# Attention on one Trainium2 core: the order of the maximum tile and the weighing within a slot of TensorE

**Profiler page.** The page is one execution under the profiler, slowest core; times in us unless marked ns, Lnnn a source line. Parts: engine busy times, 40 slices in busy tenths (PEclk is TensorE's granted clock), DMA queues, the critical chain, the costliest instruction groups (busy, mean ns, idle before and its releaser), DMA issues.

```text
span 1556.9 us, 52126 instructions
## 1 busy us (share of the span) xinstructions
PE 1460.5 (94%) x22428; PEld 942.3 (61%) x22428; DVE 1257.2 (81%) x1927; ACT 936.0 (60%) x1358; POOL 480.7 (31%) x647
## 2 busy tenths in 40 slices
PE   5989998999999998978999999997999999999996
PEld 4868785445455454446888888885545545545543
DVE  7766757998998887847888888888898898898871
ACT  5545565776776776774444454431677676676684
POOL 2544442335334344352000000000233434434434
PEclk9999999999999999999999999996999999999998
DMA  3467821524615416014122122149441442532301
GB/s 136 140 148 171 216 81 60 129 58 109 131 46 132 108 49 183 17 49 138 35 83 81 50 82 83 44 87 160 88 112 46 137 104 58 143 84 65 106 4 56
DMA packets 119974, 148.22 MB, mean 95 GB/s; under 512 B 10720, under 2 KB 92768, under 8 KB 119392
## 3 DMA queue, kind: packets, MB, share of 16 engines
q1 hardware_dynamic: 119744, 144.88, 36.2%
HBM read 93.19 MB, written 50.86 MB: 93 GB/s over the span
## 4 chain that ended last, share of the span: by engine, by line
PE 77%; DVE 14%; issue 3%; ACT 2%; POOL 2%; DMA 1%; SPq 1%; POOLq 0%; DVEq 0%; ACTq 0%
PE ps L1533 15%; PE ps L1576 15%; PE ps L1598 14%; PE ps L832 11%; PE ps L868 8%; DVE max_in L1422 6%; PE ps L843 4%; PE ps L1508 3%; PE ps L854 2%; PE ps L1538 2%; ACT a_probs L1394 1%; PE ps L1498 1%; DVE f_hT L491 1%; DVE f_hid L675 1%; DVE f_beats L711 1%
## 5 line engine op out<-in xcount | busy, mean ns | idle before, releaser
L1422 DVE TENSOR_REDUCE max_in<-ps 128x2 f32<-128x1024 f32 (+3 forms) x768 | 700.7, 948 | 107.1 <-PE ps L1533 76.6
L1394 ACT ACTIVATE a_probs<-ps 128x1024 f32<-128x1024 f32 (+3 forms) x768 | 596.9, 809 | 252.4 <-PE ps L1576 249.6
L1533 PE MATMUL ps<-a_stack 96*32 96x512 bf16 (+5 forms) x5736 | 412.1, 329 | 32.5 <-DVE max_in L1422 20.5
L1576 PE MATMUL ps<-a_stack 99*32 99x512 bf16 (+3 forms) x6144 | 388.1, 328 | 7.9 <-DVE f_g_out L734 3.9
L1598 PE MATMUL ps<-a_probs,a_v 128*17 128x512 f32 (+3 forms) x3072 | 319.3, 487 | 6.1 <-POOL a_probs L1326 3.1
L1533 PEld LDWEIGHTS ps<-a_stack 96*32 96x32 bf16 (+1 forms) x5736 | 164.4, 96 | 240.0 <-DVE max_in L1422 92.1
L832 PE MATMUL ps<-f_xT,f_up 128*128 128x512 f32 x1152 | 288.2, 401 | 15.2 <-DVE f_xT L654 7.3
L1326 POOL TENSOR_SCALAR_AFFINE_SELECT a_probs<-a_probs 128x512 f32<-128x512 f32 x256 | 164.5, 643 | 366.5 <-ACT a_probs L1394 366.4
L832 PEld LDWEIGHTS ps<-f_xT,f_up 128*128 128x128 f32 x1152 | 215.3, 191 | 70.2 <-DVE f_hid L675 13.7
L1576 PEld LDWEIGHTS ps<-a_stack 99*32 99x32 bf16 x6144 | 123.6, 96 | 122.3 <-issue 34.7
L1538 PE MATMUL ps<-causal,ident_b 128*32 128x32 bf16 (+2 forms) x3820 | 187.3, 186 | 0.0
(11 more groups left out here) (111 smaller groups left out, 1320.2 us busy)
## 6 DMA issues: line engine op xcount, KB each, us to landing
a_stack<-qk_parts SPq DMA_DIRECT2D x384, 128.0 KB
qk_parts<-f_parts SPq DMA_DIRECT2D x32, 768.0 KB, 6.0
values<-f_v_out SPq DMA_DIRECT2D x16, 544.0 KB, 4.3
a_v<-values SPq DMA_DIRECT2D x64, 136.0 KB, 2.5
gate<-f_g_out SPq DMA_DIRECT2D x16, 512.0 KB, 3.0
a_g_in<-gate SPq DMA_DIRECT2D x32, 256.0 KB, 3.8
f_x_in<-in_x SPq DMA_DIRECT2D x8, 512.0 KB, 4.6
a_x_old<-in_x SPq DMA_DIRECT2D x16, 256.0 KB, 2.8
```

What stands on the lines that cost most here:

```text
L1394: nc.scalar.activation(probs[:, at:at + 2, 0:w], pair_at(("E", no), w), ACT.Exp).then_inc(exp_done, 1)
L1422: nc.vector.tensor_reduce(max_in[:, gn % 2, piece, 2 * p:2 * p + 2, i], pair_at(("M", no), w), AX.X, ALU.max).then_inc(max_taken, 1)
L1533: ins = nc.tensor.matmul(out[c:c + strip], q_stack[g][0:PRODUCTS, head, i * P + c:i * P + c + strip], keys, start=True, stop=True)
L1576: ins = nc.tensor.matmul(out[c:c + VW], k_stack[g][0:PRODUCTS + MAXROWS, head, j * P + c:j * P + c + VW], q_stack[g][0:PRODUCTS + MAXROWS, ...
```

**Old kernel.**

- time, median of 3 (lowest to highest): 1554.82 us (1553.77 to 1563.8)
- profiled execution: its time, its span: 1558.64 us, 1556.9 us
- busy share of the span: PE 94%, PE weight load 61%, DVE 81%, ACT 60%, POOL 31%
- mean granted TensorE clock: 0.979
- chain of waits that ended last, by engine: PE 77%, DVE 14%, issue 3%, ACT 2%, POOL 2%
- chain, by line: PE L1533 15%, PE L1576 15%, PE L1598 14%, DVE L1422 6%

**Task.**

```python
scores = jnp.einsum('bhqd,bhkd->bhqk', q, k) * scale
causal = jnp.tril(jnp.ones((t, t), dtype=bool))
scores = jnp.where(causal, scores, jnp.finfo(scores.dtype).min)
attn = jax.nn.softmax(scores, axis=-1)
out = jnp.einsum('bhqk,bhkd->bhqd', attn, v)
```

**Patch.** In each slot PE issues the maximum tile directly behind the scores, and the weighing (every second slot) comes last. Nothing else is altered: neither the tiles, the plan of the banks, the semaphores, nor the order on the other engines.

```diff
                     scores(b, g, n)
+                    if slot_no(b, g, n) + AHEAD < ALL:
+                        max_tile(pe, slot_no(b, g, n) + AHEAD)
                     s = weighed_at(n)
                     if s is not None and s >= 0:
                         weigh(b, g, s)
                     elif s is not None and bg >= 0:
                         weigh(bg, gg, len(STEPS) + s)
-                    if slot_no(b, g, n) + AHEAD < ALL:
-                        max_tile(pe, slot_no(b, g, n) + AHEAD)
```

**Estimate beforehand.** The prediction took PE and DVE, coupled through seven PSUM banks, to bound attention. A gain of 38 us from DVE's idle time less 10 us for transposes gave net 28 us: 1527 us, range 1498 to 1558 us.

**Effect.** Change in run time: +1.1%.

The changed kernel takes 1576.33 us (median of 4 runs, 1571.59 to 1578.66), beside 1557.79 us for the kernel before on the same chip: ratio 1.0112, 95% interval 1.0067 to 1.0157. It is slower, by 18.5 us. The profiled execution has a span of 1574.2 us, against 1556.9 us.

The account below looks back on a forecast made before the run.

Parts of the forecast that it names:

- DVE stays fed: In attention, without the weighing between, PE makes scores and maximum tile in 1.05 us, against DVE's 1.22 us of work left.
- half of 76.6 us gained: Of DVE's idle time ahead of maxima, 76.6 us ends with maximum-tile matmuls; half of it, 38 us, was to go.
- the pieces of a slot: PE's attention work per slot: scores 0.51 us, maximum tile 0.54 us, weighing 0.83 us every second slot.
- Transposes, 10 of at most 35 us: DVE's 64 transposes, ahead of the same slot's maximum, wait up to 0.54 us longer for weighings: 35 us, 10 charged.
- Exponentials, nothing in the sum: Later weighing delays scores for ACT, which has 252.4 us idle; waits for banks of wide exponentials were charged nothing.
- the strongest way to the other side: Maximum tiles wait for wide exponentials' banks: PE stalls 0.2 us in 384 slots, about 1600 us; slower by over 1%: 0.15.
- Modelled busy time: In attention PE's 98.55 us busy in 100 is modelled and hides short stalls, so DVE's idle tenth is the room.

**Why the prediction was wrong.**

The prediction said 1527 us, a gain of 28 us; measured were 1576 us beside 1558 us, a loss of 18.5 us, and outside its range.

**The cause of the loss.** TensorE now comes to the maximum tile of a slot ahead of the weighing, 0.83 us sooner, and in some slots the reader of its banks isn't done. TensorE waits, with a weighing behind the maximum tile that could run. The loss is 17.0 us in slots 0 and 12, where the reader is ScalarE's exponential, and 3.9 us in slot 4, where the reader is a maximum that VectorE takes only after its transpose of the weighed sums; slots 6 and 7 give 8.4 us back. The table has the change of each slot against the kernel before, in us, over the 32 groups of both layers, from the start of its scores' matmuls to that of the next slot's. In its columns are the whole change (1576.3 us), the new order in slots 0, 4, 12 and 16 only (1566.5 us), and the whole change with VectorE's transposes of the weighed sums moved behind the maximum of their slot (1556.7 us):

| slot | whole change | four slots only | transposes moved |
|---|---|---|---|
| 0 | +8.5 | +9.2 | +8.7 |
| 12 | +8.5 | +8.7 | +8.6 |
| 4 | +3.9 | -0.8 | -12.4 |
| 6 and 7 | -8.4 | -8.4 | -7.9 |
| all others | +1.1 | -0.9 | +2.9 |
| sum | +13.7 | +7.7 | 0.0 |

(Slot 4 of one group had a single stop of 3.4 us in the kernel before; without it the three figures for slot 4 are some 3 to 4 us higher. Between the two profiled spans are 17.3 us: 4.1 of them lie ahead of the first scores, where the change moves nothing, and 0.6 us are won back between the layers.)

In slots 0 and 12 the maximum tile starts within 0.15 us of the end of the exponential that read its banks, in 52 of 60 cases (in 1 of 60 before): 17.0 us. In slot 4 it waits for maxima 11.5 us in 19 cases, where it was none, each time for a maximum with a transpose right ahead of it in VectorE's order. Moving the transposes ends these waits, takes 16.3 us out of slot 4 and with it the whole loss: ratio to the kernel before 1.0007 (0.9982 to 1.0031). The later weighing does hold up the transposes (35 of 64 times, 6 before), but that is the smaller part: with the new order in four slots only they wait 7 times, and slot 4 still has 8.2 us of waits behind them. The 0.97 us of transpose and reciprocal ahead of the maximum are enough.

With maxima and exponentials over an eighth of the columns the losses of slots 0 and 12 are gone in most groups (1.2 and 2.4 us in all) and the wait behind the transposes is left, 7.1 us: the new order took 1490.1 us, the old one 1477.5 us, and the new one with the transposes moved 1479.1 us. So the order costs TensorE nothing of its own.

The Trainium skill, page "PSUM — Partial Sum Buffer", section "Engine vs sequencer instructions", says that VectorE's queue is strictly first in, first out, and that matmuls start and complete in program order. The chain after the change agrees: a maximum of 0.29 us waits behind a transpose of 0.73 and a reciprocal of 0.25 us, and a weighing of 0.86 us behind the maximum tile that waits for it.

**"DVE stays fed", half of 76.6 us gained.** This step failed. I took it that, with the weighing out from between scores and maximum tile, VectorE would get its tiles sooner. Its idle time ahead of the maxima went from 107.1 to 111.9 us. What ended those idle times changed, not their sum: of two neighbouring pairs of maximum tiles one has the weighing in between, in either order, and a pair that loses it is followed by one that gains it. I had counted the slots that gain and not the next ones. The price of 1.22 us for a wide maximum and the pieces of a slot were right (1222 ns after, too).

**Transposes, 10 of at most 35 us.** The mechanism was named and mis-sized, and its way to the end was missed. The charge was for VectorE's own idle time ahead of them, which rose by only 5.8 us (25.6 to 31.4); what counts is the maximum that stands behind the transpose, and the tile that waits for its banks: 11.5 us of waits in slot 4, and 16.3 us of slot 4 when the transposes are moved.

**Exponentials, nothing in the sum.** The prediction named the wait of the maximum tile for the banks of a wide exponential as the strongest way to the other side, 1600 us, and put it at nothing in its forecast. This failed as well. The waits went from 3.2 us in 8 cases to 12.9 us in 42, and slots 0 and 12 got 17.0 us longer. The rival itself was too large: it asked for 0.2 us in 384 slots, and some 0.27 us in 64 is what came. Its sum doesn't add up either, as 384 times 0.2 us are 77 us and would give 1632 us. In the kernel with the transposes moved the 12.9 us of waits and 17.3 us in slots 0 and 12 are still there; the shorter slots 4, 6 and 7 pay for them.

**Modelled busy time.** That TensorE's 98.55 us in 100 hide short stalls was taken as room for a gain. The room was real: with maxima and exponentials over an eighth of the columns, and TensorE's work whole, the old order took 1477.5 us. The change didn't reach it.

**What stays open.** The costs don't add up: the new order only in slots 0, 4, 12 and 16 took 1566.5 us, only in the other eight 1584.0 us, in all twelve 1576.3 us. In the second of these the waits for maxima were 43.4 us; that this comes from neighbouring maximum tiles with no weighing between them was read off the order and the slots of the waits (2, 6 and 14), and not isolated. The move of the transposes costs the old order 11.7 us (1568.4 us), and its trace shows a wait of 10.0 us in 23 cases of the weighing in slot 4 for the transpose of slot 2, which neither the kernel before nor the new order has; no run took that wait away by itself. How much of the 12.4 us by which slot 4 gets shorter, with new order and moved transposes, belongs to the one or the other wasn't split. The gain of 8.4 us in slots 6 and 7 wasn't followed up either.

**What to carry to other kernels.**

When a piece moves in one engine's order, follow it into the order of the engine that reads it: here the cost was not the wait of the transposes, but the maximum that stood behind them in their queue, and the banks that it held. Two orders that are matched to each other can each be worse with the other one changed: here old with old and new with new took 1557 us, and the mixed pairs 1576 and 1568 us, each by a wait of its own. And before a gain is booked for a piece taken out from between two others, count where it comes to lie in the next round of the loop.

**What the runs showed of the hardware that was not expected.**

TensorE's matmuls gained nothing and lost nothing by the order of the float32 weighings among the bf16 tiles (each has a bf16 tile ahead of it and one behind it in either order): with readers of an eighth of the columns 1479.1 us in the new order (transposes moved) and 1477.5 us in the old. At full width the group means stayed within 2 ns (329 to 328, 328 to 326 and 487 to 485 ns).

Cutting the readers of the score tiles further soon stops paying: halves took 65.6 us off the old order (1557.0 to 1491.5 us), eighths 78.4 us (1555.9 to 1477.5 us).
